# A sorted expert layer: tiles of 64 slots, and weights addressed through TensorE's registers

**Trace summary.** The page is one execution under the profiler, slowest core; times in us unless marked ns, Lnnn a source line. Parts: engine busy times, 40 slices in busy tenths (PEclk is TensorE's granted clock), DMA queues, the critical chain, the costliest instruction groups (busy, mean ns, idle before and its releaser), DMA issues.

```text
span 164.7 us, 3657 instructions
## 1 busy us (share of the span) xinstructions
PE 139.6 (85%) x1318; PEld 93.6 (57%) x1318; DVE 117.4 (71%) x390; ACT 82.1 (50%) x201; POOL 84.9 (52%) x84
## 2 busy tenths in 40 slices
PE   6689999967998875866795966699999899999991
PEld 2275866344674442733553625567788677778850
DVE  1688983999449935879377899769499876755542
ACT  3036369756796469353819006162944445344421
POOL 1644723946973566667749579602021999800000
PEclk9955559999999999999999699999999999999999
DMA  5999920000000000000000029433543663556301
GB/s 154 338 426 429 432 96 0 0 0 4 2 0 0 4 0 0 0 8 0 0 0 0 0 94 381 166 127 131 203 183 131 257 251 135 229 220 253 133 0 64
DMA packets 5057, 19.97 MB, mean 121 GB/s; under 512 B 560, under 2 KB 1200, under 8 KB 4528
## 3 DMA queue, kind: packets, MB, share of 16 engines
q1 hardware_dynamic: 5040, 19.75, 30.6%
HBM read 7.69 MB, written 0.52 MB: 50 GB/s over the span
## 4 chain that ended last, share of the span: by engine, by line
PE 39%; DVE 36%; ACT 13%; issue 4%; POOL 3%; DMA 2%; DVEq 0%; ACTq 0%; POOLq 0%
PE bank L610 6%; ACT expert_out L486 4%; PE bank L603 4%; ACT z L413 3%; PE bank L605 3%; PE bank L604 3%; DVE stats L948 3%; DVE hidden_lo L1102 3%; DVE hidden_lo L1254 3%; POOL rstd L329 3%; DVE w L238 2%; PE bank L664 2%; PE bank L888 2%; PE bank L860 2%; PE bank L626 2%
## 5 line engine op out<-in xcount | busy, mean ns | idle before, releaser
L610 PE MATMUL bank<-ones 128*128 128x512 f16 x105 | 30.1, 429 | 3.4 <-ACT expert_out L486 2.2
L238 POOL TENSOR_SCALAR w<-slot_row,pos 128x512 f16<-128x512 f16 (+1 forms) x18 | 26.3, 1478 | 9.0 <-DVE pos L1197 9.0
L363 POOL TENSOR_TENSOR x_res<-x_res,expert_out 128x512 f32<-128x512 f32 x16 | 20.8, 1298 | 14.0 <-ACT expert_out L486 13.0
L1254 DVE SCALAR_TENSOR_TENSOR hidden_lo<-bank,hidden_hi 128x512 f16<-128x512 f32 x22 | 15.1, 688 | 13.5 <-ACT hidden_hi L574 13.4
L574 ACT ACTIVATE hidden_hi<-bank 128x512 f16<-128x512 f32 x22 | 13.1, 596 | 21.4 <-PE bank L605 21.4
L341 POOL TENSOR_TENSOR w_split<-w,w_split 128x512 f16<-128x512 f32 x16 | 18.6, 1182 | 3.6 <-ACT w_split L424 3.6
L610 PEld LDWEIGHTS bank<-ones 128*128 128x128 f16 x105 | 10.6, 107 | 15.0 <-issue 6.2
L329 POOL TENSOR_TENSOR rstd<-var_eps,minus_half 128x4 f32<-128x4 f32 x8 | 8.2, 1020 | 20.9 <-DVE var_eps L957 17.0
L1102 DVE SCALAR_TENSOR_TENSOR hidden_lo<-bank,hidden_hi 128x512 f16<-128x512 f32 x16 | 11.0, 687 | 9.3 <-ACT hidden_hi L477 9.3
L875 PE MATMUL bank<-tile_weights,hidden_hi 128*128 128x128 f16 x88 | 15.9, 219 | 0.4 <-DVE hidden_lo L1254 0.3
L603 PE MATMUL bank<-w_hi,hidden_hi 128*128 128x128 f16 x64 | 11.5, 220 | 5.4 <-DVE hidden_lo L1102 5.4
(11 more groups left out here) (192 smaller groups left out, 398.9 us busy)
## 6 DMA issues: line engine op xcount, KB each, us to landing
tile_weights<-w_split SPq DMA_DIRECT2D x22, 512.0 KB, 3.2
w<-in_w_dram SPq DMA_DIRECT2D x2, 2048.0 KB, 15.1
w<-in_w_dram SPq DMA_DIRECT2D x1, 1024.0 KB, 7.5
attn_weights<-in_attn_dram SPq DMA_DIRECT2D x1, 1024.0 KB, 9.5
x_res<-in_x_dram SPq DMA_DIRECT2D x2, 256.0 KB, 4.1
early<-in_early_dram SPq DMA_DIRECT2D x1, 384.0 KB, 3.7
out_dram<-x_res SPq DMA_DIRECT2D x1, 256.0 KB, 3.4
out_dram<-x_res SPq DMA_DIRECT2D x2, 128.0 KB, 1.7
```

The source lines that it names most:

```text
L238: return eng.tensor_scalar(G[:, t, a:b], iotas[:, a:b], pos[:, t:t + 1], None, ALU.is_equal)
L363: pool.tensor_tensor(half(x, b), half(x, b), yg[:, u % 3, :].rearrange("p (k d) -> p k d", k=K), ALU.add).then_inc(s("x2"), 1)
L610: mm(bank[at][:, :], ones16[:, :], ones16[:, :].unsqueeze(1).to_broadcast([P, 4, P]), start=True, stop=True, skip_group_check=True)
L1254: v.scalar_tensor_tensor(hl[:, t % 2, :], h1_bank[t % 2][:, :], 0.0, hh[:, t % 2, :], ALU.max, ALU.subtract).then_inc(s("h1_lo"), 1)
```

**Starting point.**

- time, median of 3 runs: 166.48 us (166.36 to 166.74)
- time of the profiled execution: 166.47 us
- its span in the profile: 164.7 us
- TensorE matmul busy: 139.6 us, 85%
- VectorE busy: 117.4 us, 71%
- ScalarE busy: 82.1 us, 50%
- GpSimd busy: 84.9 us, 52%
- DMA queue 1: 19.75 MB, 30.6% of 16 engines' span
- tile weights by DMA: 22 copies of 512 KB, 3.2 us from issue to landing

**Reference program.**

```python
logits = x_flat @ w_gate + b_gate
probs = jax.nn.softmax(logits, axis=-1)
route_p = jnp.max(probs, axis=-1)
route_idx = jnp.argmax(probs, axis=-1)
h = jnp.einsum('nd,edm->enm', x_flat, W1) + b1[:, None, :]   # 128 -> 512
h = jax.nn.relu(h)
y = jnp.einsum('enm,emd->end', h, W2) + b2[:, None, :]       # 512 -> 128
n = b * t
out = y[route_idx, jnp.arange(n)] * route_p[:, None]
```

**Modification.** A tile now has 64 slots, and two of them are worked on as a pair, side by side in the columns of one bank. The first 64 tokens of expert e always have tile e, so that the experts of the first 8 tiles are known when the kernel is built. What an expert has beyond 64 tokens goes to overflow tiles, at most 7 a batch, whose expert is data: TensorE reads their numbers from SBUF into its registers and addresses the weights with them where they lie. The copies to `tile_weights` are gone. 15 tiles make 8 pairs a batch, the last of one tile. `down1` now keeps the weights stationary and gives a transposed output, which is copied by ScalarE and turned by a transpose (`turn_sorted`) before it is given back. Between the batches the first two gathers of the second batch, its row of positions and its first `up1` come after the last `down1` of the first batch.

```diff
-    TS = K + X - 1
-    S = TS * P
-    GROUPS = ((0, 1), (1, 3), (3, 7), (7, 11))
-    NG, GW = len(GROUPS), 4
+    W = 64
+    TO = N // W - 1
+    TT = X + TO
+    S = TT * W
+    TS = X
+    assert TS * 2 == TT + 1
+    GROUPS = ((0, 1), (1, 3), (3, 6), (6, 8))
+    NG, GW = len(GROUPS), 3
...
+        def tiles(t):
+            return range(2 * (t % TS), min(2 * (t % TS) + 2, TT))
...
-            for t in range(TILES):
-                if t % TS == 0:
-                    sp.wait_ge(s("tile_expert"), t // TS + 1)
-                e = nc.sync.value_load(texi[0:1, t:t + 1], min_val=0, max_val=X - 1)
-                if t >= NW:
-                    sp.wait_ge(s("y1_ps"), t - NW + 1)
-                sp.dma_start(wt[:, t % NW], w1s[:, bass.ds(e, 1)]).then_inc(s(f"weights_in{t % NW}"), 16)
...
+            def yT_copy(t):
+                act.wait_ge(s("yT_ps"), t + 1)
+                if t >= 2:
+                    act.wait_ge(s("y1_ps"), t - 1)
+                a.copy(yc[:, t % 2, :], yT_bank[:, 0:P]).then_inc(s("yT_copy"), 1)
...
+            def load_experts(b):
+
+                pe.wait_ge(s("tile_expert"), b + 1)
+                for j in range(TO):
+                    at = b * (TO + 1) + j
+                    tile_expert[b, X + j] = nc.tensor.value_load(texi[0:1, at:at + 1], min_val=0, max_val=X - 1)
+
+            def weights(t, i, layer, part, c):
+
+                if i < X:
+                    return w1s[:, i, layer, part, c * P:(c + 1) * P]
+                return w1s[:, bass.ds(tile_expert[t // TS, i], 1), layer, part, c * P:(c + 1) * P].rearrange("p a n -> p (a n)")
...
-                for c in range(M1):
-                    wh, wl = (wt[:, t % NW, 0, part, c * P:(c + 1) * P] for part in range(2))
-                    last = mm3(h1_bank[t % 2][:, c * P:(c + 1) * P], wh, wl, zsh[:, g % 2, o:o + P], zsl[:, g % 2, o:o + P], start=False)
+                for i in tiles(t):
+                    o = i * W - GROUPS[g % NG][0] * P
+                    for c in range(M1):
+                        last = mm3(h[:, c, i % 2, :], weights(t, i, 0, 0, c), weights(t, i, 0, 1, c),
+                                   zsh[:, g % 2, o:o + W], zsl[:, g % 2, o:o + W], start=False)
...
-                for c in range(M1):
-                    wh, wl = (wt[:, t % NW, 1, part, c * P:(c + 1) * P] for part in range(2))
-                    hc, lc = (h[:, t % 2, c * P:(c + 1) * P] for h in (hh, hl))
-                    mm(bank[y1_bank(t)][:, 0:D], hc, wh, start=c == 0, stop=False, skip_group_check=True)
-                    mm(bank[y1_bank(t)][:, 0:D], lc, wh, start=False, stop=False, skip_group_check=True)
-                    mm(bank[y1_bank(t)][:, 0:D], hc, wl, start=False, stop=False, skip_group_check=True)
+                for i in tiles(t):
+                    y = yT_bank[:, i % 2 * W:(i % 2 + 1) * W]
+                    for c in range(M1):
+                        wh, wl = (weights(t, i, 1, part, c) for part in range(2))
+                        o = c * P + i % 2 * W
+                        last = mm3(y, wh, wl, hh[:, t % 2, o:o + W], hl[:, t % 2, o:o + W], start=False, stop=c == M1 - 1)
+                last.then_inc(s("yT_ps"), 1)
+
+            def turn_sorted(t):
+
+                pe.wait_ge(s("yT_copy"), t + 1)
...
+                tr(y1_bank[:, 0:D], yc[:, t % 2, :], ident[:, :]).then_inc(s("y1_ps"), 1)
...
             for t in range(TILES):
-                if t + 1 < TILES:
+                if (t + 1) % TS:
                     up1(t + 1)
+                if t == 6:
+                    ranks(1)
                 if t in GATHER:
                     gather(*GATHER[t])
+                if t % TS == 2:
+                    load_experts(t // TS)
                 down1(t)
                 if t:
-                    give_back(t - 1)
+                    turn_sorted(t - 1)
+                if t > 1:
+                    give_back(t - 2)
...
+                if t == TS - 1:
+                    gather(NG, 0, K)
+                    gather(NG + 1, 0, K)
                     pos_rows(1)
+                    up1(TS)
```

More of the change, by code:

```diff
@@ L20 @@
 LATE = (("routerT", 8), ("w_gate", 8), ("b_gate", 8), ("before", 128), ("iota8", 8),
-        ("before8", 64), ("thresholds", 64), ("tile_starts", 88), ("row_expert", 4))
+        ("before8", 64), ("thresholds", 64), ("tile_starts", 64), ("row_expert", 4), ("first8", 8), ("over_step", 8))
 def offsets(table):
@@ L138, in gated_blocks_kernel @@
         w1s = sb("w1_split", [P, X, 2, 2, F1], F16)
-        NW = 4
-        wt = sb("tile_weights", [P, NW, 2, 2, F1], F16)
         rth = sb("router_hi", [P, 2 * X], F16)
@@ L145, in gated_blocks_kernel @@
         b12s = sb("b12_hi_lo", [BR, P + D], F16)
-        sel = sb("tile_is_expert", [BR, B, TS, M1], F16)
+        sel0 = sb("row_of_expert", [BR, X, M1], F16)
+        sel = sb("tile_is_expert", [BR, B, TO + 1, M1], F16)
         hh = sb("hidden_hi", [P, 3, 512], F16)
@@ L166, in gated_blocks_kernel @@
         ntile = sb("tiles_of", [P, B, X])
-        bas8 = sb("base_terms", [P, X, X])
-        base = sb("base", [P, B, X])
+        bas8 = sb("base_terms", [P, X, X + 1])
+        step8 = sb("over_base", [P, B, X])
+        rank8 = sb("rank_first", [P, K, X])
         pt8 = sb("pos_terms", [P, K, X])
@@ L171, in gated_blocks_kernel @@
         send = sb("slots_end", [BR, X])
-        tcmp = sb("tile_over", [BR, TS, X])
-        tex = sb("tile_expert", [BR, TS])
-        texi = sb("tile_expert_int", [1, B * TS], I32)
+        tcmp = sb("tile_over", [BR, TO + 1, X])
+        tex = sb("tile_expert", [BR, TO + 1])
+        texi = sb("tile_expert_int", [1, B * (TO + 1)], I32)
         diag = sb("pos_diag", [P, T, P], F16)
@@ L186, in gated_blocks_kernel @@
         yT = sb("returned_T", [P, N])
+        yc = sb("sorted_out_T", [P, 2, P])
         yhl = sb("sorted_out", [P, 2, 2, D], F16)
@@ L216, in on_pool @@
         def on_pool(g, k):
-            return k in ((), (), (2, 3), range(K))[g] if g < NG else g > NG
+            return k in ((), (), (2, 3), range(K))[g] if g < NG else g > NG + 1
         def slots(g):
[L220 to L226, removed]
+            return GROUPS[g % NG][0] * P, min(GROUPS[g % NG][1] * P, S)
+        def tiles(t):
+            return range(2 * (t % TS), min(2 * (t % TS) + 2, TT))
+        GATHER = {0: (2, 0, 2), 1: (2, 2, 4), 2: (3, 0, 2), 3: (3, 2, 4),
+                  TS: (6, 0, 2), TS + 1: (6, 2, 4), TS + 2: (7, 0, 2), TS + 3: (7, 2, 4)}
+        SORTED = {2: 2, 4: 3, TS + 2: 6, TS + 4: 7}
         TILES = B * TS
@@ L256, in gated_blocks_kernel @@
         turned_bank = ((bank[0],), (bank[4], bank[5]))
-        def y1_bank(t):
-            return 2 if t >= TS and t % 2 else 7
+        yT_bank, y1_bank = bank[7], bank[2]
         def gather_bank(g):
@@ L294, in _ @@
                 sp.dma_start(w1[:, i, :], A["w1"][:, i, :]).then_inc(s(f"w1_in{i}"), 16)
-            sp.wait_ge(s("w1_lo"), W1S)
-            for t in range(TILES):
-                if t % TS == 0:
-                    sp.wait_ge(s("tile_expert"), t // TS + 1)
-                e = nc.sync.value_load(texi[0:1, t:t + 1], min_val=0, max_val=X - 1)
-                if t >= NW:
-                    sp.wait_ge(s("y1_ps"), t - NW + 1)
-                sp.dma_start(wt[:, t % NW], w1s[:, bass.ds(e, 1)]).then_inc(s(f"weights_in{t % NW}"), 16)
-                if t == TS + 5:
-                    sp.wait_ge(s("x4"), 1)
-                    sp.dma_start(tok(out, 0), half(x, 0)).then_inc(s("stored"), 16)
+            sp.wait_ge(s("x4"), 1)
+            sp.dma_start(tok(out, 0), half(x, 0)).then_inc(s("stored"), 16)
             for part, (k0, k1) in enumerate(END_PARTS[1]):
@@ L559, in y1_hi @@
                     act.wait_ge(s("returned"), t - 1)
-                a.copy(yhl[:, t % 2, 0, :], bank[y1_bank(t)][:, 0:D]).then_inc(s("y1_hi"), 1)
+                a.copy(yhl[:, t % 2, 0, :], y1_bank[:, 0:D]).then_inc(s("y1_hi"), 1)
             def returned_T(b):
@@ L570, in _ @@
             for t in range(TILES):
+                if t == TS:
+                    sorted_hi(NG)
+                    sorted_hi(NG + 1)
                 act.wait_ge(s("h1_ps"), t + 1)
                 if t >= 2:
-                    act.wait_ge(s("y1_ps"), t - 1)
+                    act.wait_ge(s("yT_ps"), t - 1)
                 a.activation(hh[:, t % 2, :], h1_bank[t % 2][:, :], ACT.Relu).then_inc(s("h1_hi"), 1)
@@ L577, in _ @@
                 if t:
-                    y1_hi(t - 1)
+                    yT_copy(t - 1)
+                if t > 1:
+                    y1_hi(t - 2)
                 if t == 0:
                     exp1(3)
-                if t == 2:
+                if t == 1:
                     probs1_hi(3)
+                if t == 3:
+                    apply(3, 1)
                 if t == 4:
-                    apply(3, 1)
-                if t == 5:
                     zT_hi(3, 1)
                     z_hi(1)
-                if t == 7:
+                if t == 6:
```

(127 more changed lines are left out.)

4 lines of the change are left out of this document (2 added, 2 removed).

**Predicted.** TensorE was taken to set the pace in the expert layer's two loops. From 166.5 us, 14.5 us went and 10.5 us came (reads 6, addresses 4, end 0.5): 162.5 us, stated as 162, range 153 to 172.

**Outcome.** The kernel now needs 6.6% more time.

The changed kernel takes 177.4 us, the kernel before 166.6 us: a ratio of 1.066 (95% interval 1.058 to 1.073). It is slower by some 11 us where I had forecast 4 us less. The profiled execution took 177.05 us, and its span is 175.2 us against 164.7 us.

A forecast was written before the change was run, and what follows sets the result against it.

The forecast's parts named there:

- 64-column matmuls: Expert layer pairs: weight loads should not hold a 64-column matmul with its own weights above an estimated 0.028 us.
- The gain of the tiling: Expert layer: pairs of 64-slot tiles take 33.4 instead of 44.9 us, shorter gathers 3 us less; 14.5 us gained.
- 0.5 us at the end: Cost of the added copy and transpose at the end: 0.5 us.
- the slower case: Sequencer stops fully per read (10 us), computed addresses add 10 us, batch gap 2 us: about 174 us; slower 0.38.
- the 3 us that were put on the gathers: Gathers cover 960 slots instead of 1,408 per batch, an estimated 3 us less.
- The reads: 14 expert numbers read into TensorE's registers: 0.7 us each, 10 us, some hidden behind matmuls and routing wait; 6 counted.
- The computed addresses: Overflow tiles: some 336 matmuls need a computed address; no row prices it, 4 us put there.
- the two terms of the sequencer's work: Work in line with TensorE's matmuls: 6 us for the 14 register reads and 4 us for the computed addresses.

**Why the prediction was wrong.**

**The main cause.** The kernel is slower because TensorE's own sequencer now does the addressing, in line with the matmuls: with the 14 reads into registers and the computed addresses both taken out, and the 64-slot tiles kept, it took 155.3 us; with the reads put back 167.3 us (12.0 more); with the addresses as well 177.4 us (10.2 more). That is 22 us against the 11.3 us that the tiling gains over the 166.5 us of before. The prediction had put 10 us there.

**64-column matmuls.** The step was that a matmul of 64 columns with its own weights takes 0.028 us, as 8-column matmuls already followed each other after 0.02 to 0.03 us with a fresh load each. It was right: 0.029 us (104.52 - 104.49 = 0.03 us a step, 0.09 us for three). The Trainium skill, TensorE: Matmul & The Clock Gate, section Back-to-back issue gap, gives N / 2.4 + 2.5 ns at the upper clock for an isolated matmul, which makes an estimate of 29 ns for 64 columns. The trace agrees with it, though here each matmul has its own weights. For such a stream the same section gives about 81 ns at 128 columns; here 128 columns took 0.055 us before the change (121.03 - 120.98), so the measurement decides against that figure.

**The gain of the tiling.** The step put 14.5 us, less 0.5 us at the end, on fewer slots and shorter gathers. The tiling alone gave 11.3 us. A pair took 2.25 instead of 2.17 us, about 1 us over both batches, and at the end of the first batch TensorE stood still for 1.9 us waiting for VectorE's hidden values, which queue there behind the second batch's slot arithmetic. TensorE's clock falls there too: in the run without registers it is at 0.50 from 124.0 to 126.3 us. I had named a gap between the batches only in the slower case. The mechanism was right, the size 3 us too large; how the 3 us divide between the pairs, the wait, the clock and the 3 us that were put on the gathers was not run apart.

**The reads.** The step counted 0.7 us for each of 14 reads, 10 us in all, and let 4 us of it hide behind queued matmuls. The price of a read was right: in the changed kernel 14 of them take some 9.2 us. That 4 us would hide was wrong: seven in a row leave TensorE standing still for 4.0 and 3.8 us. And the step put at nothing what followed the stops: the granted clock was at 0.50 for 3.0 us and 5.2 us of work behind the two. At that level a 512-column matmul takes 0.43 us instead of 0.22 us and a 64-column one 0.053 us instead of 0.029 us, so about half of such a stretch is lost. In the run with the reads and fixed addresses the two stretches have 2.8 and 5.1 us of work, and half of that, 4.0 us, with 7.9 us of idle comes close to the measured 12.0 us. With the 14 reads placed one or two before each pair the clock is at 1.00 where the reads stand, the idle is 1.8 us and the kernel takes 157.9 us. How the 9.3 us saved there divide between less idle (6.1 us) and the clock (the rest) is arithmetic, not a separate run. The Trainium skill, TensorE: Matmul & The Clock Gate, Part 1: The HAM clock gate, says that activity releases the throttle and idleness brings the lower clock back; the trace agrees, with 0.50 behind the stops of 4.0 us and of 3.8 us. The stretch from 163.6 us, taken up below, is not told by that sentence, as TensorE was not idle before it.

**The computed addresses.** The step put 4 us on 336 matmuls, with no row to price them. The right unit was not the matmul but the new address: 224 of them, one register instruction each (0.046 us by its record), 10.2 us together, 0.045 us each in the time of the kernel. With one address per tile and layer, 28 in all, and every overflow matmul still addressed through a register, the kernel took 167.2 us, as with none. In a single overflow pair the price is higher, (4.23 - 2.25) / 32 = 0.06 us; across the kernel some of it lay in the shadow of waits that exist anyway, such as the one for VectorE at the end of the first batch (1.9 us with fixed addresses, 0.5 us with computed ones). The half-clock stretch of the changed kernel from 163.6 to 167.0 us, which no idle precedes, has no cause that is shown: with all 224 addresses computed, but seven registers filled by one load, no such stretch stood there. What it costs was not measured apart.

**The sum.** The forecast was 166.5 - 14.5 + 6 + 4 + 0.5 = 162.5 us. What ran was 166.5 - 11.3 + 12.0 + 10.2 = 177.4 us. The steps that failed are the two terms of the sequencer's work: the reads, of which 4 us were taken to hide and the lower clock behind them was put at nothing (6 us, measured 12.0 us), and the computed addresses, which no row priced (4 us, measured 10.2 us). The tiling's term missed by 3 us. The prediction also named a way to end slower, at 174 us: each read stops the sequencer fully (10 us) and each of 336 matmuls waits 0.03 us for its address (10 us). It came closest and was given the lesser chance. That its total is so near is in part luck: the addresses were 224 at 0.045 us, and it left the lower clock behind the reads out as well.

**What to carry to other kernels.**

Before a stream of short matmuls is addressed through registers, count the sequencer's work: 0.05 us for each new address where a 64-column matmul takes 0.03 us, and about 0.65 us for each read when several stand in a row. Let one computed address serve as many matmuls as it can; the runs here that did so (with 28 or 32 addresses) left out the right weights, so how far it goes in the whole computation was not shown. Fill several registers with one load (7 at once, for a gain of 5.3 us with the computation whole), and place reads one or two at a time behind queued work, where 14 of them cost 2.7 us instead of 12.0 us; the two were not run together. A change of tiling and a change of addressing should be timed apart: here one gained 11 us and the other lost 22.

**What the runs showed of the hardware that I had not expected.**

- Using a register as a matmul's weight address costs nothing that shows; making its value does. 336 such matmuls with 28 or 32 addresses ran within 0.1 and 0.7 us of fixed ones.
- The granted clock fell to 0.50 behind stops of 4.0 and 3.8 us, stayed at 1.00 behind one of 2.6 us and fell again behind one of 2.4 us, so that the length of the stop alone does not decide. It also fell once, from 163.6 to 167.0 us, in a stretch where TensorE was never idle but had computed addresses between its matmuls; in the run with as many computed addresses and one load for seven registers it did not.
- The sequencer's pace did not follow TensorE's clock. At 0.50, right behind three matmuls of 512 columns, the next 29 of 64 columns with computed addresses followed each other after 0.053 us, their instructions having been queued meanwhile. From then on three of them took 0.25 us (166.24 to 166.49 us), the same as at 1.00 (123.85 to 124.10 us).
- A read into a register is 0.64 us or a little more from one to the next: by the register records the load takes 0.30 us, the two instructions behind it 0.15 and 0.02 us, and the rest stands between them. One load that fills seven registers takes 1.1 to 1.25 us and shortened the stop from 4.0 to 2.6 us.
